# A copy in eight pieces from an accumulation buffer to the output, issued one after another's landing

### What is the reference?

```python
x = x + tanh(g_xattn) * cross_attention(layernorm(x), ctx_1024)   # 16 heads, 154 keys
h = layernorm(x)                                                 # 4096 tokens, D = 256
shared = (silu(h @ shared_w1) * (h @ shared_w2)) @ shared_w3       # width 1024
scores = sigmoid(h @ router_w)                                   # 16 experts
top = top_k(scores + expert_bias, 2)
routed = sum over e in top of  scores[e] * ((silu(h @ w1[e]) * (h @ w2[e])) @ w3[e])
out = x + tanh(g_ffn) * (shared + routed)
```

### What does the change do?

Ahead of each piece but the first, the sync engine waits until all pieces issued before it have landed. Every DMA adds 16 to its semaphore on landing, so `16 * c` means that `c` pieces have.

```diff
                 for c in range(NCH):
                     rows_ = slice(c * CH, (c + 1) * CH)
+                    if c:
+                        sp.wait_ge(out_stored, 16 * c)
                     sp.dma_start(out_rows[rows_, :].rearrange("(p t) d -> p t d", p=P),
                                  sums[rows_, :].rearrange("(p t) d -> p t d", p=P)).then_inc(out_stored, 16)
```

### What did one profiled run look like?

One profiled execution on the slowest core, in us unless ns is written; L12 is line 12 of the kernel. 1 busy time (PEld: TensorE's weight loads), 2 busy tenths in 40 slices (PEclk: granted clock), 3 DMA queues, 4 the chain that ended last, 5 costly groups with the idle time before them and its releaser, 6 DMA issues.

```text
span 934.5 us, 14604 instructions
## 1 busy us (share of the span) xinstructions
PE 808.0 (86%) x4180; PEld 618.7 (66%) x4181; DVE 501.9 (54%) x1286; ACT 351.5 (38%) x676; POOL 332.3 (36%) x344
## 2 busy tenths in 40 slices
PE   4785999999998864899999999999078999999953
PEld 2552665766666443688888888888067888888842
DVE  2573767766866432474434434433855666666632
ACT  2223666666665651333323323322612222222210
POOL 3001012112121200147673471561613655654524
PEclk9786999999999975899999999999579999999977
DMA  8963547647555211953430330311814665665574
GB/s 141 237 187 112 181 123 206 193 137 209 152 170 206 80 46 45 309 178 105 128 94 23 118 96 12 123 67 48 170 37 77 101 101 91 102 102 84 98 219 46
DMA packets 106870, 115.74 MB, mean 124 GB/s; under 512 B 35037, under 2 KB 85581, under 8 KB 106701
## 3 DMA queue, kind: packets, MB, share of 16 engines
q1 hardware_dynamic: 73624, 85.15, 31.5%
q0 software_dynamic: 16640, 18.95, 12.6%
q10 hardware_dynamic: 16565, 11.12, 4.6%
HBM read 61.67 MB, written 57.41 MB: 127 GB/s over the span
## 4 chain that ended last, share of the span: by engine, by line
PE 37%; DMA 10%; DVE 7%; issue 2%; ACT 2%; POOLq 1%; SPq 0%; DVEq 0%; POOL 0%; ACTq 0%
PE bank L1629 10%; PE bank L1630 10%; PE bank L1631 10%; DMA sums<-ys,tile_home 9%; PE bank L1702 4%; DVE w_lo L1558 2%; DVE x_sb L1547 1%; PE bank L1679 1%; PE bank L1695 1%; DVE act_s L1520 1%; ACT act_hi L1396 1%; ACT act_s L1394 1%; DVE act_lo L1523 0%; DMA w<-in_L_ffn_routed_w_dram 0%; POOLq L1344 0%
## 5 line engine op out<-in xcount | busy, mean ns | idle before, releaser
L1354 POOL DMA_INDIRECT sums<-ys,tile_home x80 | 123.8, 1548 | 129.0 <-DVE ys L1586 79.0
L861 DVE TENSOR_REDUCE mx<-S 128x2 f32<-128x308 f32 x256 | 107.5, 471 | 45.6 <-PE S L1036 44.2
L1629 PE MATMUL bank<-xT_hi,s_hi 128*128 128x512 f32 x256 | 100.7, 394 | 1.6 <-DVE act_s L1520 1.2
L1629 PE MATMUL bank<-w_hi,xsT_hi 128*128 x160 | 71.7, 448 | 33.4 <-DVE xsT_lo L1565 33.4
L1630 PE MATMUL bank<-xT_lo,s_hi 128*128 128x512 f32 x256 | 100.3, 392 | 0.0
L1520 DVE TENSOR_TENSOR act_s<-act_s,bank 128x512 f32<-128x512 f32 x64 | 44.0, 687 | 104.5 <-ACT act_s L1394 104.4
L1631 PE MATMUL bank<-xT_hi,s_lo 128*128 128x512 f32 x256 | 99.6, 389 | 0.0
L693 ACT ACTIVATE probs<-S 128x512 f32<-128x512 f32 x160 | 89.8, 601 | 15.3 <-PE S L1048 8.4
L1328 POOL DMA_INDIRECT slots_x<-w,idx x64 | 65.1, 1017 | 74.1 <-DMA w<-xn_rows 52.6
L1394 ACT ACTIVATE act_s<-bank 128x512 f32<-128x512 f32 x64 | 38.2, 597 | 123.4 <-PE bank L1631 123.4
L1702 PE MATMUL bank<-w,hidT 128*128 x320 | 83.3, 383 | 0.4 <-DVE ys L1586 0.4
(11 more groups left out here) (177 smaller groups left out, 1596.2 us busy)
## 6 DMA issues: line engine op xcount, KB each, us to landing
q_st<-query_rows SPq DMA_DIRECT2D x48, 256.0 KB, 4.4
slots_x<-zeros SPq DMA_DIRECT2D x40, 256.0 KB, 4.4
xs<-slots_x ACTq DMA_DIRECT2D x78, 128.0 KB
w<-in_L_ffn_routed_w_dram SPq DMA_DIRECT2D x4, 1792.0 KB, 16.7
x_sb<-in_x_dram SPq DMA_DIRECT2D x8, 512.0 KB, 5.1
query_rows<-qh SPq DMA_DIRECT2D x16, 256.0 KB, 2.0
query_rows<-ql SPq DMA_DIRECT2D x16, 256.0 KB, 2.0
xn_rows<-xn2c SPq DMA_DIRECT2D x8, 512.0 KB, 5.6
```

The lines of the kernel that those rows point to most:

```text
L861: v.reduce_max(mx[:, t, :, p], bank(q, kind, u)[:, 0:2 * SK].rearrange("p (k i) -> p i k", i=2), AX).then_inc(sa_read, 1)
L1354: pool.indirect_dma_start(out=sums, out_offset=bass.IndirectOffsetOnAxis(ap=tile_home[i][:], axis=0), in_=ys[i][:], in_offset=None, comput ...
L1629: mm(out_, lhs_hi, rhs_hi, start=start, stop=False)
```

### How long did it take before?

| | before |
|---|---|
| median of the timed runs | 931.86 us |
| the profiled execution | 936.25 us |
| its span | 934.5 us |
| PE busy | 808.0 us (86%) |
| DVE busy | 501.9 us (54%) |
| DMA in the chain that ended last | 10% of the span |
| granted TensorE clock, mean | 0.931 |

### Faster or slower?

The kernel now needs 0.75% less time.

| | before | with one piece in flight |
|---|---|---|
| median of the timed runs | 932.04 us | 924.62 us (923.77 to 926.87) |
| ratio, 95% interval | | 0.9925 (0.9907 to 0.9942) |
| span of the profiled execution | 934.5 us | 925.2 us |
| start of the copy | 891.6 us | 888.9 us |
| last landing of the copy | 909.2 us | 923.8 us |

The kernel is 7.4 us faster by the medians; 930.0 us was forecast, with a range from 925.5. The two profiled spans differ by 9.3 us. Of these, 2.6 us lie ahead of the copy, where the change does nothing; the profiled execution of before, 936.25 us, is itself 4 us above its median, and that of after, 926.87 us, 2 us above its own. The part behind the start of the copy fell from 42.96 to 36.22 us, which is 6.7 us: up to the issue of the last add it is 28.2 us instead of 34.9, and from there on it is 8.0 to 8.1 us in both.

A forecast was written before the change was run, and what follows sets the result against it. The chain of eight pieces was to bound the kernel: 891.6 plus 36.8 gives 928.4, against 930.3 for the last add, 1.9 us less, with 4.2 us after landing unchanged; 931.9 less 1.9 is 930.0 us, range 925.5 to 936.5.

The forecast's parts named there:

- The cost of the burst: Tail of the kernel before: eight 512 KB pieces issued within 5.3 us slow the adds, costing the tail about 11 us.
- The adds with one piece in flight: Tail adds to the sums: slowed much less beside one piece, ending at 919 to 924 us, near 929 at 1 us more each.
- The chain of pieces: Output copy from 891.6 us: eight pieces one after another at 4.6 us on average, 36.8 in all, ending at 928.4 us.
- eight pieces in a row become the path that ends last: Kernel's tail: the copy, ending at 928.4 us, replaces the last add's landing at 930.3 us as what ends last, 1.9 us less.
- 4.2 us from landing to the end of the span stay: End of the kernel: after the last landing, 4.2 us to the end of the span remain unchanged.
- The way to the other side: Copy beside the adds: pieces take 5.4 us, not 4.4, copy ends at 935.6, time 937 us; slower by over 0.2%: chance 0.30.

### Why the forecast had the direction and missed the size

The measured cause: the engine that ends last in this kernel is GpSimd, which issues the adds to the sums. Its DRAIN at the end of the block lasts until 3.98 us after its last add has landed, and 0.2 us later the span ends. All eight pieces in flight at once held two adds up for 12.7 and 15.2 us, and the last add landed 38.76 us after the copy had started. With one piece in flight the longest add took 5.4 us, and the last landed after 32.02 us. That is 6.7 us less in one profiled execution of each kernel, against 7.4 us by the medians (924.6 instead of 932.0 us; ratio 0.9925, 0.9907 to 0.9942). The forecast was 930.0 us, with 925.5 as its lower bound.

**The cost of the burst: right.** The forecast said that the copy, though off the path itself, cost the tail about 11 us through the adds. With the copy left out the kernel took 919.3 us, and the kernel before took 930.4 beside it: 11.1 us.

**The adds with one piece in flight: right, at the slow end.** The last was expected to land 27 to 32 us after the start of the copy. It was issued 28.2 us after it and landed 3.8 us later, at 32.0.

**The chain of pieces: right within 2 us.** The forecast took 4.6 us for each of the eight pieces in a row and 36.8 in all; measured were 4.4 and 34.9. That is even less than the 4.5 us that it allowed without any sharing of the DMA engines with the adds. For a piece, the Trainium skill's page "DMA: Bandwidth & Descriptors", section "Anatomy of one DMA — SWDGE (gpsimd) path", fits a fixed 2.0 us plus the bytes at 436 GB/s to DMAs of the other kind of queue. By that an estimate is 3.2 us for 512 KB and 2.6 for 256 KB; the medians here, DRAM to DRAM beside the adds, are 4.4 and 3.0, and the measurement decides.

**The failed step: "eight pieces in a row become the path that ends last", with "4.2 us from landing to the end of the span stay".** The 4.2 us were read behind the landing of the last add, and put behind the landing of the last piece too. Behind an add they are right, to 0.01 us in seven traces: they are GpSimd's DRAIN and the end of the block. Behind a piece they are not there. When the copy ended last, in the one execution with sixteen pieces of 256 KB, 0.5 us followed its landing; and where GpSimd ended last the copy landed anywhere from 17 us before the issue of the last add to 6.7 us after it, without moving the 4.2 us. So the term was too large by 3.7 us for the copy. Put right by this alone, the forecast's copy ends at 891.6 + 36.8 + 0.5 = 928.9 on the scale of a 934.5 us span, 5.6 us less, and the forecast would have been 926.3 us, inside its range but still with the copy last. With the measured 34.9 the copy is through at 927.0, and GpSimd, whose last add lands after 32.0 us, at 891.6 + 32.0 + 4.2 = 927.8. So GpSimd ends last, and 934.5 becomes 927.8: 6.7 us less rather than 1.9.

That GpSimd and not the copy sets the end was tested by making the copy faster. With two pieces in flight the copy landed 20.4 us after its start instead of 34.9, and the kernel took 926.4 us, 2 us more than with one. Had the copy ended last, it would have become faster. The room that the copy has with one piece in flight is small: it landed 1.4 us before the end, of which 0.5 are needed.

**The way to the other side: it did not come.** The kernel was to get slower, to 937 us, if each piece took 5.4 us beside the adds; the slowest took 4.7.

Why a burst hurts the adds so much is explained only in part. The harm grows with the pieces in flight: the longest add took 5.4 us with one, 6.7 with two, 13.9 with four. When each piece walked its rows in another order, so that the burst moved in packets of 1 KB rather than 32 KB, the first adds landed in 6.8 to 9.4 us and the kernel was 0.4% faster than before (0.9962, 0.9947 to 0.9977), although its copy took 19.7 us from the first issue to the last landing, not 17.6. So the same bytes can do less harm. That the size of the packets is the reason is likely and not shown: the issues of the pieces were also spread over 7.0 us instead of 4.5. The Trainium skill's page "DMA: Bandwidth & Descriptors", section "Queues, rings and completion order", says that each DMA engine serves its queues in turn and changes only between packets. The run with 1 KB agrees with it in direction; whether its packets are those that the profile counts, no run here shows. What keeps the adds at 7 to 9 us and not 4 stays open, and so does why GpSimd's DRAIN goes on for 3.98 us after the last landing.

### What carries over to other kernels?

- Ask of the end of a kernel which engine ends last, not which transfer lands last: here GpSimd needed 4.2 us more after the landing of its own last transfer, and the sync engine 0.5 us after that of the copy, so the copy could land up to 3.7 us later than the last add and not be what ends last. Each engine's DRAIN at the end of the block shows who was last, and the sync engine's wait there confirms it (3.8 us of waiting meant that it had been through for that long; 0.2 us meant that it was the last).
- A bulk copy off the critical path can still be the costliest thing in a tail, through small transfers on the path beside it. Limit what it has in flight to what its slack pays for, here one piece of 512 KB: two gave back 2 us, four all, while smaller pieces one by one spared the adds but made the copy itself last.

### What did the runs show that was not expected?

- GpSimd's DRAIN ended 3.98 us after its last add had landed in all eight traces, whether a copy ran beside it, had ended, or was not there. The chain of the profile does not show this: in the kernel before its last piece is `POOLq L1213`, which ends at 928.0 us in a span of 934.5.
- That chain follows GpSimd even where the copy ended last. With sixteen pieces it ends in the line below, at 915 us, while the sync engine worked on to 937.3; so the chain alone does not tell which engine ended last.

```profile
912.85 2.24 POOLq L1213
```

- Four pieces in flight were as bad as eight: 13.9 against 15.2 us for the longest add, and 1.0019 (0.9992 to 1.0045) of the time of the kernel before.
